# Layer 3's mixer: the even chunks' exponents by one subtraction on GpSimd and one clamp on ScalarE

## The chip, the cores and the metric

One Trainium2 chip, all 8 NeuronCores. An image of the batch goes to two cores; both compute it in full up to the last expert layer, of which each computes its half of the output columns. The metric is the device time in microseconds of the slowest core. In the profile the engines are PE (TensorE, matmuls), PEld (its weight loads), DVE (VectorE), ACT (ScalarE), POOL (GpSimd) and SP (SyncE, whose queue issues DMAs). Each engine works through its own list of instructions in order; between engines there are only semaphores.

## What is computed

The model has four layers: a selective-scan layer, a convolution with computed kernels, an attention layer with experts, and a bidirectional state-space mixer with experts. The change lies in the mixer of layer 3. For each direction and each chunk of tokens, with running sums `Acs` of the step sizes:

```python
Lmat = jnp.exp(_segsum(dAc))          # exp(Acs[l] - Acs[s]) for s <= l, else 0
Y_diag = einsum(Cc, Bc, Lmat, xc)
states = einsum(Bc, decay_st, xc)     # state that a chunk leaves
Y_off  = einsum(Cc, prev, exp(Acs))   # what the earlier chunks' state adds
y = Y_diag + Y_off + xh * D
yg = y * silu(z)
yn = yg * rsqrt(mean(yg * yg) + eps) * norm_w
out = yn @ out_proj
```

`Lmat` is what the change touches: for every pair of tokens of a chunk and every head the kernel needs the exponent of a difference of two running sums. The difference is clamped so that no exponent is positive; the pairs that don't count are taken away later by a mask.

## The kernel before

The mixer handles 4096 tokens in 8 tiles of 512, first forward and then backward, so 16 tiles. A tile has 4 chunks `u` of 128 tokens; `c = 4t + u` counts all 64. Each engine has a list written out by hand in `tile(t, k)`; nothing is scheduled by a program. The names that matter:

- `wide[k]` (SBUF): the running sums of a tile, one row broadcast to all partitions, loaded by SP a tile ahead. Two buffers.
- `seg[u % 2]`: the clamped differences and then their exponents. `seg[0]` (even chunks) lies in PSUM and is shown as `s_seg_ps`, `seg[1]` (odd) in SBUF as `s_seg_sb`.
- `mix[u]` (SBUF, four buffers): VectorE's product of the exponents with the masked `C B`, which TensorE reads as an operand of the y matmuls.
- `xdt`, `xdd`, `cb`, `b_tok`: small products of a chunk; `xdt` and `cb` are VectorE's, `xdd` is GpSimd's.
- `c_fade[u]`: `C` times its own exponent; ScalarE makes the exponent, GpSimd the product ("fade").
- `square`, `square_sum`, the mean matmul (`MS`, onto `k_mean`) and `rstd`: the norm of the tile before.

**ScalarE.** `decays(t, k, u)` makes the exponents of a chunk: four `Relu` (L2577, one per head, since each head has its own bias in `scalar(t, u, RUN)`), the exponent of `c_fade` (L2582) and the exponent of the differences (L2585). In a tile's list stand `decays` of chunks 2 and 3 of this tile, the silus of the next tile (table load, gates, `xs`, `b_t`, `c_t`, table load), `decays` of chunks 0 and 1 of the next tile, with the convolution's first taps (`taken`), the squares of the tile before and its `rstd` between them.

**VectorE.** For each chunk `cb`, `xdt`, `b_tok` and the product `mix` (L2686), then the state update of an earlier chunk (L2699); between them three convolutions of three steps each (L2664), the skip (L2711) and the residual add (L2719). Chunk 3's state update stands in the next tile's list, behind chunk 0's product.

**GpSimd.** For each chunk fade (L2800) and `xdd` (L2791); between them the convolution's edges, the norm's product (L2849), the gates (L2808) and `square_sum` (L2813).

**TensorE.** `chunk_in` (four small matmuls into `turn_ps`) and `chunk_out` (the state matmuls, L2449, and the y matmuls, L2459 and L2462), and one 128x512 fill of a PSUM bank between any two of them. The order in a tile: chunk 0 in, X1, chunk 3 of the tile before out, chunk 1 in, BC, chunk 0 out, Z0, chunk 2 in, OUT, chunk 1 out, Z1, chunk 3 in, MS, X0, chunk 2 out. `chunk_out` waits for `xdd`, `mix`, the fade, and for the state update of the chunk before; MS waits for `square_sum`.

## Time and profile before

Three timed runs: median 2082.85 us, 2080.92 to 2084.97.

| what | us |
|---|---|
| profiled execution, its own time | 2101.28 |
| its span (core 7, the slowest) | 2099.6 |
| spans of the eight cores | 2042.8 to 2099.6 |
| median span of cores 0 to 3, granted clock 0.957 | 2047.9 |
| median span of cores 4 to 7, granted clock 0.919 | 2090.9 |
| PE busy on core 7 | 1873.1 (89%) |
| DVE busy on core 7 | 1578.5 (75%) |
| ACT busy on core 7 | 1239.6 (59%) |
| POOL busy on core 7 | 1163.9 (55%) |

The busy times are sums over the whole program, which is a sequence of stages with different limits. The mixer is one of them: on core 7 its first Relu starts at 1579.3 us and its last at 1939.6. The granted clock is the share of TensorE's full clock that the chip allowed, as a mean over a stretch. A row of the view in order of time has the start, the length (from the first start to the last end, where a row stands for several instructions) and, in brackets, how long the engine had idled before it and what ended the wait.

### The profile page before, as it was taken

What the parts mean: (1) busy time and instruction counts of PE and PEld (TensorE: products, weight loads), DVE (VectorE), ACT (ScalarE), POOL (GpSimd) and SP (SyncE); (2) the same over time, 40 slices, a digit from 0 to 9 for tenths busy, and PEclk for the clock granted to TensorE, in tenths of its full rate; (3) what the DMA queues carried; (4) which work ended last, traced back from release to release, by engine and by line L of the source; (5) the groups of instructions that cost most, each with busy time, mean ns of one, the idle gap of its engine ahead of it and who ended that gap; (6) DMA issues with size and microseconds to landing.
All of it is one profiled execution on the core that took longest, in us unless ns stands there. A gap on an engine that the chain in (4) does not pass through costs nothing. (4 is left out here: it accounts for less than half of the span.)

```text
span 2099.6 us, 23779 instructions; the slowest of 8 cores (2042.8 to 2099.6 us)
## 1 busy us (share of the span) xinstructions
PE 1873.1 (89%) x7006; PEld 858.4 (41%) x7006; DVE 1578.5 (75%) x2159; ACT 1239.6 (59%) x2370; POOL 1163.9 (55%) x815
## 2 busy tenths in 40 slices
PE   8889898988888988879799999997878999999888
PEld 3333333333333333323344444434645555555344
DVE  4899999999999999958688888863036766666231
ACT  5667777777777777523455555541058788887410
POOL 1699999999999999939500000021004555556110
PEclk9999999999999999999899999998987777777778
DMA  4444444444444444300150000005714223321074
GB/s 92 143 161 162 162 162 162 161 162 162 162 162 161 162 162 162 140 1 1 31 194 1 1 1 1 1 1 167 255 42 123 81 83 108 102 81 51 0 232 110
DMA packets 87822, 225.91 MB, mean 108 GB/s; under 512 B 16678, under 2 KB 43022, under 8 KB 69262
## 3 DMA queue, kind: packets, MB, share of 16 engines
q1 hardware_dynamic: 86170, 224.38, 32.7%
q8 instruction: 56, 0.92, 0.2%
q14 instruction: 72, 0.59, 0.1%
q10 hardware_dynamic: 1524, 0.02, 0.0%
HBM read 222.15 MB, written 2.23 MB: 107 GB/s over the span
## 5 line engine op out<-in xcount | busy, mean ns | idle before, releaser
L1172 DVE TENSOR_TENSOR_SCAN m_state<-m_fade_ps,m_carried,m_driven 128x512 f32<-128x512 f32 x512 | 622.2, 1273 | 24.4 <-ACT m_fade_ps L1077 24.4
L1254 POOL TENSOR_TENSOR m_seen<-m_state,m_c_wide 128x1024 f32<-128x1024 f32 x254 | 593.5, 2355 | 27.6 <-DVE m_state L1172 21.7
L951 PE MATMUL m_y_ps<-m_seen,k_ident 128*128 128x512 f32 x1024 | 495.0, 611 | 22.7 <-POOL m_seen L1254 22.4
L1077 ACT ACTIVATE m_fade_ps<-m_dt,m_decay 128x512 f32<-128x512 f32 x512 | 349.4, 690 | 240.2 <-DVE m_state L1172 238.2
L951 PEld LDWEIGHTS m_y_ps<-m_seen,k_ident 128*128 128x128 f32 x1024 | 188.3, 192 | 305.2 <-issue 215.0
L1735 ACT ACTIVATE at_weight<-at_score_ps,aq_below 128x512 f32<-128x512 f32 x256 | 175.9, 687 | 144.5 <-PE at_score_ps L1696 115.7
L1160 DVE TENSOR_TENSOR m_driven<-m_dtu_ps,m_b_wide 128x1024 f32<-128x1024 f32 x192 | 230.5, 1208 | 0.9 <-DVE m_carried L1186 0.9
L240 POOL TENSOR_TENSOR k_x<-k_x,fr_raw 128x512 f32<-128x512 f32 x8 | 12.5, 1557 | 355.3 <-DVE fr_raw L234 355.3
L1747 DVE TENSOR_TENSOR at_w_low<-at_weight,at_w_high 128x512 f16<-128x512 f32 x256 | 177.2, 692 | 8.8
L1220 POOL TENSOR_TENSOR m_driven<-m_dtu,m_b_wide 128x1024 f32<-128x1024 f32 x64 | 150.6, 2353 | 31.4 <-POOLq L274 31.4
L909 PE MATMUL m_pre_ps<-l_normed,m_wconv_t 128*128 128x512 f32 x240 | 127.4, 628 | 28.7 <-ACT m_u L1013 28.7
L1745 DVE CAST at_w_high<-at_weight 128x512 f16<-128x512 f32 x256 | 109.2, 427 | 42.3 <-ACT at_weight L1735 13.2
L2791 POOL TENSOR_TENSOR s_xdd<-s_xdt,b_scalars 128x256 f32<-128x256 f32 x64 | 55.4, 866 | 115.4 <-DVE s_xdt L2678 115.4
L1694 PE MATMUL at_score_ps<-aq_q_low,aq_q_high 128*128 128x512 f16 x256 | 97.7, 382 | 2.8 <-PEq L274 2.8
L1695 PE MATMUL at_score_ps<-aq_q_high,aq_q_low 128*128 128x512 f16 x256 | 97.6, 381 | 0.0
L1696 PE MATMUL at_score_ps<-aq_q_high 128*128 128x512 f16 x256 | 97.5, 381 | 0.0
L1710 PE MATMUL at_out_ps<-at_w_high,aq_v_high 128*128 128x512 f16 x256 | 97.0, 379 | 0.0
L1712 PE MATMUL at_out_ps<-at_w_high,aq_v_low 128*128 128x512 f16 x256 | 97.0, 379 | 0.0
L1715 PE MATMUL at_out_ps<-at_w_low,aq_v_high 128*128 128x512 f16 x256 | 97.0, 379 | 0.0
L2699 DVE SCALAR_TENSOR_TENSOR s_state<-s_state,b_scalars,s_state_ps 128x128 f32<-128x128 f32 x124 | 37.4, 344 | 75.1 <-PE s_y_ps L2462 75.0
L909 PEld LDWEIGHTS m_pre_ps<-l_normed,m_wconv_t 128*128 128x128 f32 x240 | 46.4, 199 | 93.1 <-issue 50.0
L2800 POOL TENSOR_TENSOR s_c_fade<-s_c_fade,s_c_t 128x256 f32<-128x256 f32 x64 | 46.6, 729 | 51.6 <-ACT s_c_fade L2582 51.6
(492 smaller groups left out, 3288.5 us busy)
## 6 DMA issues: line engine op xcount, KB each, us to landing
m_b_wide<-rows_dram SPq DMA_DIRECT2D x64, 1024.0 KB, 7.2
m_c_wide<-rows_dram SPq DMA_DIRECT2D x64, 1024.0 KB, 6.2
f_ring<-in_L_ffn_weight SPq DMA_DIRECT2D x96, 512.0 KB, 12.3
s_wide<-sf_rows SPq DMA_DIRECT2D x8, 1024.0 KB, 6.3
s_wide<-sb_rows SPq DMA_DIRECT2D x8, 1024.0 KB, 6.2
f_ring<-in_L_ffn_weight SPq DMA_DIRECT2D x32, 256.0 KB, 4.3
s_pairs<-sf_rows SPq DMA_DIRECT2D x16, 256.0 KB, 7.1
s_pairs<-sb_rows SPq DMA_DIRECT2D x16, 256.0 KB, 7.0
```

Source lines behind the costliest of these rows:

```text
L909: last = nc.tensor.matmul(pre_ps[:], wconv_t[v][:, h, k, :], normed[:, bass.ds(t * TILE + k, TILE)], start=(k == 0), stop=(ends and t > 0))
L951: nc.tensor.matmul(y_ps[h][:], const.ident[:], seen[:, n % AHEAD, h, :], start=False, stop=(n == NS - 1)).then_inc(y_done, 1)
L1077: nc.scalar.activation(ring_bank(q, n, h)[:], dt[q % 2][:, h, :], ACT.Exp, scale=decay[:, h, n:n + 1]).then_inc(fade_done, 1)
L1160: nc.vector.tensor_tensor(driven[:, s % DRIVES, :, :], dtu_ps[:], b_wide[g % 2][:, s % ROWS, :].unsqueeze(1).to_broadcast([CH, HALVES, TILE]),
L1172: nc.vector.tensor_tensor_scan(state[:, n % AHEAD, h, :], ring_bank(q, n, h)[:], driven[:, s % DRIVES, h, :], carried[q % 2][:, h, n:n + 1 ...
L1220: nc.gpsimd.tensor_tensor(driven[:, s % DRIVES, :, :], dtu[q % 2][:], b_wide[g % 2][:, s % ROWS, :].unsqueeze(1).to_broadcast([CH, HALVES, ...
L1254: nc.gpsimd.tensor_tensor(seen[:, n % AHEAD, :, :], state[:, n % AHEAD, :, :], c_wide[g % 2][:, s % ROWS, :].unsqueeze(1).to_broadcast([CH ...
L1694: nc.tensor.matmul(score_ps[g % SCORES][:], q_high[:, keys], q_low[:, queries], start=True, stop=False)
L1695: nc.tensor.matmul(score_ps[g % SCORES][:], q_low[:, keys], q_high[:, queries], start=False, stop=False)
L1735: nc.scalar.activation(weight[:, g % SLOTS, :], score_ps[g % SCORES][:], ACT.Exp, bias=below[:, 0:1], scale=1.0 / math.sqrt(CH), accum_out ...
L1745: nc.vector.tensor_copy(w_high[:, g % SLOTS, :], weight[:, g % SLOTS, :]).then_inc(w_split, 1)
L1747: nc.vector.tensor_tensor(w_low[:, g % SLOTS, :], weight[:, g % SLOTS, :], w_high[:, g % SLOTS, :], ALU.subtract).then_inc(w_done, 1)
```

## The change

For an even chunk (`u` 0 or 2) the differences are no longer formed inside ScalarE's four `Relu`. GpSimd subtracts the running sums for all four heads in one instruction of 128x512 (`even_gap`, running sum of the pair's one token minus that of the other, the latter broadcast along a row), and ScalarE clamps the result with one `Relu` of 128x512. Odd chunks stay as they were. The subtraction is done half a tile ahead, and its result needs a place until ScalarE reads it: it is put into a `mix` buffer of another chunk, which is free at that time. Chunk 0's lies in `mix[3]` and chunk 2's in `mix[1]` (`gap_at`). So GpSimd waits for TensorE to have read the product that lay there (`y_done`), and VectorE, before it writes the product of chunk 1 or 3, waits for the `Relu` that reads the difference (`gap_done`, two chunks on).

```diff
+        def gap_at(t, u):
+            return mix[0] if t == 0 and u == 0 else mix[3 - u]
...
                     wait_past(act, mix_done, c - 1)
-                    for h in range(HEADS):
-                        last = nc.scalar.activation(seg[u % 2][:, h, :], wide[k][:, way(t).sub(u), h, :], ACT.Relu,
-                                                    bias=scalar(t, u, RUN)[:, h:h + 1], scale=-1.0)
-                    last.then_inc(gap_done, 1)
+                    if u % 2:
+                        for h in range(HEADS):
+                            last = nc.scalar.activation(seg[u % 2][:, h, :], wide[k][:, way(t).sub(u), h, :], ACT.Relu,
+                                                        bias=scalar(t, u, RUN)[:, h:h + 1], scale=-1.0)
+                        last.then_inc(gap_done, 1)
+                    else:
+                        act.wait_ge(even_gap_done, c // 2 + 1)
+                        nc.scalar.activation(seg[u % 2][:], gap_at(t, u)[:], ACT.Relu, scale=-1.0).then_inc(gap_done, 1)
...
                     wait_past(dve, y_done, c - SUBS + 1)
+                    if u == 1 or (u == 3 and t < ALL - 1):
+                        dve.wait_ge(gap_done, c + 2)
                     nc.vector.tensor_tensor(mix[u][:], seg[u % 2][:],
...
+                def even_gap(t, k, u):
+
+                    if u == 0:
+                        pool.wait_ge(wide_loaded[k], 3 * 16 * loads(t, k))
+                    wait_past(pool, y_done, SUBS * (t - 1) + u)
+                    nc.gpsimd.tensor_tensor(gap_at(t, u)[:], wide[k][:, way(t).sub(u), :, :],
+                                            scalar(t, u, RUN).unsqueeze(2).to_broadcast([CH, HEADS, CH]), ALU.subtract
+                                            ).then_inc(even_gap_done, 1)
...
                     if t > 1:
                         norm(t - 2)
+                    if t < ALL - 1:
+                        even_gap(t + 1, 1 - k, 0)
                     fade(t, k, 1)
...
                     leave(t, k, 2)
+                    if t < ALL - 1:
+                        even_gap(t + 1, 1 - k, 2)
                     if t > 0:
                         add_squares(t - 1)
...
                 pool.wait_ge(prepared, 2)
+                even_gap(0, 0, 0)
+                even_gap(0, 0, 2)
                 over_tiles(pool, tile)
```

In GpSimd's list, a tile from its third on, before: the norm's product (`s_y0<-s_y0,s_rstd`), fade and `xdd` of chunk 1, the gates (`s_gate1`), fade and `xdd` of chunk 2, `square_sum`, fade and `xdd` of chunk 3.

```order
L2849 TENSOR_TENSOR s_y0<-s_y0,s_rstd 128x512 x2
L2800 TENSOR_TENSOR s_c_fade1<-s_c_fade1,s_c_t0 128x256
L2791 TENSOR_TENSOR s_xdd1<-s_xdt1,b_scalars 128x256
L2808 TENSOR_TENSOR s_y1<-s_y1,s_gate1 128x512 x2
L2800 TENSOR_TENSOR s_c_fade2<-s_c_fade2,s_c_t0 128x256
L2791 TENSOR_TENSOR s_xdd0<-s_xdt0,b_scalars 128x256
L2813 TENSOR_TENSOR s_square_sum<-s_square 128x512
L2800 TENSOR_TENSOR s_c_fade3<-s_c_fade3,s_c_t0 128x256
L2791 TENSOR_TENSOR s_xdd1<-s_xdt1,b_scalars 128x256
```

The same place now:

```order
L2867 TENSOR_TENSOR s_y0<-s_y0,s_rstd 128x512 x2
L2818 TENSOR_TENSOR s_mix3<-s_wide1,b_scalars 128x512
L2809 TENSOR_TENSOR s_c_fade1<-s_c_fade1,s_c_t0 128x256
L2800 TENSOR_TENSOR s_xdd1<-s_xdt1,b_scalars 128x256
L2826 TENSOR_TENSOR s_y1<-s_y1,s_gate1 128x512 x2
L2809 TENSOR_TENSOR s_c_fade2<-s_c_fade2,s_c_t0 128x256
L2800 TENSOR_TENSOR s_xdd0<-s_xdt0,b_scalars 128x256
L2818 TENSOR_TENSOR s_mix1<-s_wide1,b_scalars 128x512
L2831 TENSOR_TENSOR s_square_sum<-s_square 128x512
L2809 TENSOR_TENSOR s_c_fade3<-s_c_fade3,s_c_t0 128x256
L2800 TENSOR_TENSOR s_xdd1<-s_xdt1,b_scalars 128x256
```

Two rows are new: the subtraction for the next tile's chunk 0, into `s_mix3`, between the norm and chunk 1's fade; and that for chunk 2, into `s_mix1`, between chunk 2's `xdd` and `square_sum`.

In ScalarE's list, before: the last silu of a next tile (`s_c_t1`), the table load behind it, and chunk 0's exponents.

```order
L2567 ACTIVATE s_c_t1<-s_conv 64x512 x2
L2569 ACT_TABLE_LOAD
L2577 ACTIVATE s_seg_ps<-s_wide1,b_scalars 128x128 x4
L2582 ACTIVATE s_c_fade0<-s_pairs1 128x256
L2585 ACTIVATE s_seg_ps<-s_seg_ps 128x512
```

The same place now:

```order
L2573 ACTIVATE s_c_t1<-s_conv 64x512 x2
L2575 ACT_TABLE_LOAD
L2589 ACTIVATE s_seg_ps<-s_mix3 128x512
L2592 ACTIVATE s_c_fade0<-s_pairs1 128x256
L2595 ACTIVATE s_seg_ps<-s_seg_ps 128x512
```

The four `Relu` out of `s_wide1` became one out of `s_mix3`; nothing else moved. The list for chunk 2 differs in the same way, with `s_mix1`. VectorE's and TensorE's lists have the same instructions in the same order; VectorE's only has the two new waits.

## Rows read from the trace of the kernel before

**Rows 1.** Spans of the cores: span, mean granted TensorE clock.

```profile
core 0: 2048.7 us, clock 0.957
...
core 4: 2079.1 us, clock 0.919
...
core 5: 2085.8 us, clock 0.917
...
core 7: 2099.6 us, clock 0.918
```

**Rows 2.** Stages of core 4: range, length, busy PE, PEld, DVE, ACT, POOL, clock, DMA share, GB/s.

```profile
0.00:500.00 500.00, 473.58 (x886) 186.86 (x887) 419.20 (x391) 312.65 (x503) 397.60 (x210) 0.80 0.42 141
...
1560.00:1945.00 385.00, 330.42 (x1708) 198.27 (x1707) 268.32 (x604) 326.43 (x721) 212.98 (x302) 0.94 0.30 91
```

**Rows 3.** Stages of core 7, the mixer.

```profile
1560.00:1945.00 385.00, 352.55 (x1580) 206.21 (x1580) 254.99 (x578) 305.77 (x684) 205.44 (x284) 0.77 0.32 89
```

**Rows 4.** Stages of core 0, two stretches of the mixer.

```profile
1620.00:1640.00 20.00, 17.51 (x82) 9.96 (x83) 15.52 (x34) 15.31 (x36) 12.74 (x18) 0.91 0.28 83
...
1700.00:1720.00 20.00, 17.60 (x100) 10.80 (x99) 15.55 (x36) 18.74 (x43) 13.28 (x19) 1.00 0.41 126
```

**Rows 5.** Core 0, ScalarE in order of time: start, length, instruction, idle before.

```profile
1714.88 0.63 ACT L2594 ACTIVATE s_square<-s_y 128x512 f32<-128x512 f32 x1 [0.54 <-POOL s_y L2808]
...
1721.47 1.28 ACT L2567 ACTIVATE s_c_t<-s_conv 64x512 f32<-64x512 f32 x2
...
1724.06 1.25 ACT L2577 ACTIVATE s_seg_ps<-s_wide,b_scalars 128x128 f32<-128x128 f32 x4
...
1725.66 0.58 ACT L2585 ACTIVATE s_seg_ps<-s_seg_ps 128x512 f32<-128x512 f32 x1
```

**Rows 6.** Core 0, VectorE in order of time.

```profile
1706.40 0.60 DVE L2699 SCALAR_TENSOR_TENSOR s_state<-s_state,b_scalars,s_state_ps 128x128 f32<-128x128 f32 x2
...
1717.14 0.41 DVE L2678 TENSOR_TENSOR s_xdt<-s_turn_ps,b_scalars 128x256 f32<-128x256 f32 x1
...
1720.54 0.68 DVE L2686 TENSOR_TENSOR s_mix<-s_seg_sb,s_cb 128x512 f32<-128x512 f32 x1
...
1723.29 0.60 DVE L2699 SCALAR_TENSOR_TENSOR s_state<-s_state,b_scalars,s_state_ps 128x128 f32<-128x128 f32 x2 [2.06 <-PE s_y_ps L2462]
...
1726.27 0.69 DVE L2686 TENSOR_TENSOR s_mix<-s_seg_ps,s_cb 128x512 f32<-128x512 f32 x1 [1.26 <-ACT s_seg_ps L2585]
...
1726.88 0.60 DVE L2699 SCALAR_TENSOR_TENSOR s_state<-s_state,b_scalars,s_state_ps 128x128 f32<-128x128 f32 x2
```

**Rows 7.** Core 0, GpSimd in order of time.

```profile
1717.63 0.61 POOL L2791 TENSOR_TENSOR s_xdd<-s_xdt,b_scalars 128x256 f32<-128x256 f32 x1 [2.09 <-DVE s_xdt L2678]
...
1718.20 1.27 POOL L2813 TENSOR_TENSOR s_square_sum<-s_square 128x512 f32<-128x512 f32 x1
...
1719.43 0.72 POOL L2800 TENSOR_TENSOR s_c_fade<-s_c_fade,s_c_t 128x256 f32<-128x256 f32 x1
...
1720.58 1.12 POOL L2791 TENSOR_TENSOR s_xdd<-s_xdt,b_scalars 128x256 f32<-128x256 f32 x1 [0.42 <-DVE s_xdt L2678]
```

**Rows 8.** Core 0, TensorE in order of time.

```profile
1719.71 1.12 PE L2416 MATMUL s_pre_ps<-s_square_sum,k_mean 128*128 128x512 f32 x2
...
1725.05 0.61 PE L2449 MATMUL s_state_ps<-s_xdd,s_b_tok 128*128 128x128 f32 x4
...
1726.04 0.66 PE L2462 MATMUL s_y_ps<-s_mix,s_xdt 128*64 128x128 f32 x8
```

**Rows 9.** Core 7, TensorE in order of time.

```profile
1778.63 0.76 PE L2462 MATMUL s_y_ps<-s_mix,s_xdt 128*64 128x128 f32 x8
...
1781.71 1.34 PE L2416 MATMUL s_pre_ps<-s_square_sum,k_mean 128*128 128x512 f32 x2
```

**Rows 10.** Core 0, two square_sum of GpSimd early in the mixer.

```profile
1634.78 1.27 POOL L2813 TENSOR_TENSOR s_square_sum<-s_square 128x512 f32<-128x512 f32 x1
...
1656.77 1.27 POOL L2813 TENSOR_TENSOR s_square_sum<-s_square 128x512 f32<-128x512 f32 x1
```

More of the change, by code:

```diff
@@ L2303, in run_ssd @@
             "normed")
-        cleared = part.sem("cleared")
+        cleared, even_gap_done = part.sems("cleared even_gap_done")
         wide_loaded = part.sems("wide_loaded0 wide_loaded1")
@@ L2374, in over_tiles, with loads @@
                 tile(t, t % 2)
+        def loads(t, k):
+            return (t - k) // 2 + 1
+        def gap_at(t, u):
+            return mix[0] if t == 0 and u == 0 else mix[3 - u]
         def scalar(t, u, kind):
@@ L2585, in decays @@
                     nc.scalar.activation(seg[u % 2][:], seg[u % 2][:], ACT.Exp, scale=-1.0).then_inc(mix_exp, 1)
-                def loads(t, k):
-                    return (t - k) // 2 + 1
                 def squares(r):
```

## The prediction

> **What bounds the kernel now.** I read the spans of the cores first, then the stages by their granted clock, then one tile of the layer 3 mixer engine by engine in order of time. The spans show three kinds of core: core 0 needs 2048.7 us, core 5 2085.8 and core 7, the last, 2099.6 [rows 1]. The stages say why: core 4 (2079.1) loses its time in the first 500 us at a mean granted clock of 0.80, but runs the mixer at 0.94 [rows 1, 2]; core 7 runs the mixer itself at 0.77 [rows 3]. The profiled execution took 2101.28 us (core 7's span and 1.68 around it), the median of the three timed runs is 2082.85, which is 18.43 lower and close to cores 4 and 5. So I take the timed runs to be set by a core whose mixer runs mostly at the upper of the clock's two levels (2.4 GHz), work the change out on core 0, which shows such a mixer undisturbed (clock 1.00 in a 20 us stretch of it [rows 4]), and keep core 7's case as a rival.
>
> In that stretch ScalarE is busy 18.74 of 20.00 us, TensorE 17.60, VectorE 15.55, GpSimd 13.28 [rows 4]. By busy shares ScalarE bounds the mixer. The order of time says otherwise. A tile takes from VectorE's state update at 1706.40 to the same update at 1726.88 [rows 6], that is 20.48 us. One way between the two is this **first ring**: VectorE runs from 1706.40 to chunk 2's xdt (1717.14 + 0.41 = 1717.55); GpSimd's xdd starts at 1717.63 and square_sum follows, 1718.20 to 1719.47 [rows 7]; TensorE's mean matmul starts at 1719.71, 0.24 later, and TensorE then works its list down to chunk 3's last y matmuls, 1726.04 + 0.66 = 1726.70 [rows 8]; the state update starts at 1726.88. The only looseness is 0.24 in front of the mean matmul and 0.18 in front of the update. The **second ring** goes through ScalarE: its last silu ends at 1721.47 + 1.28 = 1722.75, a table load and four Relus follow, then the fade's and the gap's exponents [rows 5]; VectorE's product of chunk 0 waits 1.26 for them and starts at 1726.27, and the update follows directly at 1726.88 [rows 6]. So two rings close on one update within 0.18 us of each other, and shortening ScalarE's alone is worth 0.18 at most.
>
> **The change part by part.**
>
> *ScalarE loses three instructions in 32 of 64 chunks.* Four Relus of 128x128 take 1.25 together; one of 128x512 is not in the trace, its nearest row is the square of the same shape at 0.63 [rows 5]. That is 0.62 per even chunk, 1.24 per tile, but by the paragraph above it is worth almost nothing by itself: ScalarE arrives sooner, and TensorE's y matmuls arrive when they did.
>
> *GpSimd gains two subtractions of 128x512 a tile.* Such an operation with the scalar broadcast along a row is not in the trace. From above: the plain one of this size takes 1.27 (square_sum), and twice the half-sized xdd, which broadcasts its scalar in the same way, is 1.22 when xdd takes 0.61. From below: the half-sized plain fade takes 0.72, so a fixed part is 2 x 0.72 - 1.27 = 0.17, and 2 x 0.61 - 0.17 = 1.05 [rows 7]. I take 1.15. With a collision it would be 1.27 + 0.51 = 1.78, 0.51 being what xdd grows to in its other form, 1.12 against 0.61 [rows 7]: that one starts at 1720.58, beside a VectorE product of 1720.54 that reads s_seg_sb [rows 6].
>
> *The second subtraction (for chunk 2 of the next tile) stands between xdd and square_sum*, on the first ring. square_sum ends 1.15 later; 0.24 of it is looseness, less some 0.06 that a signal takes (xdd started 0.08 after xdt ended), so the mean matmul moves by 0.97, and with it everything behind it in TensorE's order: the X0 matmul, chunk 2's output, chunk 0's input, X1 and chunk 3's output. At the update another 0.10 of the 0.18 is looseness. Net 0.87 per tile (0.77 with 1.05, 0.99 with 1.27, 1.50 with 1.78). Nothing else in the ring gets shorter: VectorE's way from 1706.40 to 1717.55 contains no product that waits for ScalarE's even chunk, since those were ready.
>
> *The first subtraction (for chunk 0 of the next tile) stands in front of chunk 1's fade*, and so before xdd and the gates, on which ScalarE's squares wait (0.54 before the second one [rows 5]). It lengthens GpSimd's list there by 1.15, while ScalarE's Relu releases that list 0.62 sooner: net 0.53, less than 0.87, so it is hidden as long as no collision comes on top.
>
> *VectorE's product of chunk 3 now waits for the next tile's chunk 0 Relu*, since both use one product buffer. Before, it ran at 1720.54 [rows 6]. Now it can't start before the Relu ends: 1724.06 + 0.63 = 1724.69 [rows 5]. What is queued behind it on VectorE: chunk 2's state update (0.60), then cb, xdt and b_tok of the next tile's chunk 0. The product's 0.60 and the update bring VectorE to 1724.73 + 0.60 + 0.60 = 1725.93. TensorE waits for that update before chunk 3's state matmuls, which ran at 1725.05 [rows 8]: they slip by 0.93, the y end to 1727.63, the next update to about 1727.73, which is 0.85 late. So the second ring grows by the same amount as the first. The two lie beside each other, and the longer counts: they don't add.
>
> *VectorE's product of chunk 1* waits for the Relu of chunk 2, which has its new place well before that product; I cost it at nothing, and if ScalarE were 0.5 late there the product's wait would add as much. The loads of the wide rows are needed by GpSimd half a tile sooner than by ScalarE; they are issued a tile ahead, so I cost that at nothing too.
>
> One rule of the Trainium skill is weighed here. The row: xdd takes 0.61 in one place and 1.12 in another [rows 7], the longer beside a product whose two inputs both lie in SBUF [rows 6]. The Trainium skill, GPSIMD Engine Reference, section 1 (Specifications), says that GpSimd shares its SBUF interfaces with VectorE and is held up by VectorE instructions with two SBUF inputs. The trace agrees, by 0.51. By that rule the first subtraction or the fade behind it meets chunk 1's product, and 0.53 becomes 1.04, above 0.87: the sum would be 14 x 1.04 = 14.6 us instead of 12.2.
>
> **The sum.** The sixteen tiles have a subtraction and a square_sum in one list in 14 of them (tiles 1 to 14). 14 x 0.87 = 12.2 us; start and end of the mixer I cost at nothing (one subtraction in front of ScalarE's first Relu, one Relu less in the last tile). Against the profile's own execution: core 5 would go from 2085.8 to 2098.0, still under core 7, so 2101.28 would hardly move; against the median: 2082.85 + 12.2 = **2095 us**. With the bounds 0.77 and 1.50 it is 2093.6 to 2103.9.
>
> **The rivals.**
>
> *ScalarE bounds after all: faster.* Place: ScalarE between the squares and the next product. If the rings have more looseness than the records show, each of about 31 even chunks gives back 0.62: 19.2 us, 2064. For it: 18.74 of 20.00 busy and the product's wait of 1.26. Against it: the 0.18 that separates TensorE's arrival from ScalarE's. It decides if the subtraction costs less than 0.24 + 0.18 = 0.42, less than half of any row near it.
>
> *The slowest core is one like core 7: no change.* There TensorE is slower and the looseness larger. Its y matmuls of chunk 1 end at 1778.63 + 0.76 = 1779.39; the second subtraction has to wait for these (it overwrites chunk 1's product), then 1.05 to 1.27 and square_sum's 1.27 give 1781.7 to 1781.9, and the mean matmul started at 1781.71 [rows 9]. 0.0 to 0.3 a tile, 2083 to 2087. For it: core 7 is the last core of the profile. Against it: the timed runs lie 18 us below it.
>
> *The granted clock falls in the mixer: slower still.* In core 0's first mixer tiles the clock isn't full (0.91 from 1620 to 1640), and a tile there, from one square_sum at 1634.78 to the next at 1656.77, takes 21.99 [rows 4, 10], 1.51 more than the steady 20.48. These tiles have the same work. After the change TensorE idles about 0.97 more per tile, in front of the mean matmul. If the clock falls to its lower level (1.2 GHz) for a part of every second tile, 7 x 1.51 = 10.6 more, 2106; in every tile 2117; I give it 2110. Against it: the same core then runs for hundreds of us at 1.00 with the idle time that it has. The Trainium skill, TensorE: Matmul & The Clock Gate, Part 1, states that the slower clock is the default state and that activity releases it, which speaks for this rival.
>
> **How the numbers follow.** Forecast 0.42 (2092 to 2099), core 7's case 0.25, falling clock 0.23, ScalarE's gain 0.10. About 0.2%, 4.2 us, is what a measurement of this kernel tells from no change. Faster: ScalarE's case, 0.10. Within 0.2% (up to 2087.0): most of core 7's case, 0.20. Slower: 0.70. The range 2081 to 2114 holds the forecast, core 7's case and the falling clock up to two tiles in three, and leaves out the gain and the rest of the falling clock.
>
> **What would show it.** Right: on a core with full clock, a tile of 21.2 to 21.5 us; a wait of TensorE's mean matmul for square_sum of 0.7 to 1.0 per tile that is not there now; VectorE's product of chunk 3 waiting some 4 us (1720.54 to 1724.7) for the Relu; the Relu at 0.6 and the subtraction at 1.05 to 1.27; ScalarE's busy time in 20 us falling to about 17 with longer waits for the gates. Wrong: a tile at or under 20.4 us (the rings were loose, ScalarE bound), a tile at 22 or more with granted clock under 1.00 (the clock), or core 7's kind of core last with no longer tile.

## The result, and the profile after

The changed kernel takes 2109.45 us in the median; against the kernel before, timed beside it, the ratio is 1.0114 (95% interval 1.0087 to 1.0142), or about 24 us more. (Medians here contain executions that something outside the kernel disturbed; the ratios and their intervals leave these out.) It is slower, by about twice what was forecast.

The profiled execution took 2110.2 us. The spans of three of its cores, which answer to [rows 1]:

```profile
core 0: 2067.9 us, clock 0.952
...
core 5: 2108.3 us, clock 0.932
...
core 7: 2099.0 us, clock 0.935
```

Core 0's span grew by 19 us and core 5's by 22. I read core 0, on which the prediction was worked out. Its tiles, taken from one `square_sum` to the next (columns: range, length, busy PE, PEld, DVE, ACT and POOL, granted clock, DMA share, GB/s):

```profile
1747.57:1768.57 21.00, 18.47 (x103) 11.20 (x104) 15.55 (x36) 16.95 (x36) 15.04 (x23) 1.00 0.21 58
1768.57:1791.51 22.94, 19.66 (x100) 11.20 (x100) 16.39 (x38) 19.23 (x41) 15.09 (x23) 0.93 0.45 144
1791.51:1812.74 21.23, 18.46 (x103) 11.18 (x104) 15.85 (x36) 16.82 (x35) 15.03 (x22) 1.00 0.16 44
1812.74:1835.67 22.93, 19.64 (x100) 11.29 (x99) 16.33 (x37) 19.24 (x40) 15.08 (x22) 0.93 0.44 144
```

Before, such a tile was 20.48 long at a granted clock of 1.00 [rows 4, 6]. In this stretch a tile at 1.00 is 21.0 to 21.2 now, and every second tile has a mean clock of 0.93 and is 22.9; the six tiles ahead of the stretch take 22.3 to 23.8, at 0.86 to 0.92. Two things happened, then: the tile became longer at full clock, and the clock no longer stays at its upper level. Over core 0's mixer from 1640 to 1900 us the mean clock went from 0.99 to 0.93.

The waits that the prediction named are there. GpSimd on core 0, chunk 2's `xdd`, the new subtraction and `square_sum`, which answer to [rows 7]:

```profile
1811.17 0.61 POOL L2800 TENSOR_TENSOR s_xdd<-s_xdt,b_scalars 128x256 f32<-128x256 f32 x1 [2.08 <-DVE s_xdt L2685]
1811.74 1.04 POOL L2818 TENSOR_TENSOR s_mix<-s_wide,b_scalars 128x512 f32<-128x512 f32 x1
1812.74 1.27 POOL L2831 TENSOR_TENSOR s_square_sum<-s_square 128x512 f32<-128x512 f32 x1
```

TensorE on core 0: Z0 and OUT in a tile with a fall of the clock, OUT in the next tile without one, and the mean matmul (answers to [rows 8]):

```profile
1781.70 1.12 PE L2422 MATMUL s_pre_ps<-b_xh,b_sbin_w 128*128 128x512 f32 x2 [0.93 <-DVE s_conv L2671]
...
1785.28 3.63 PE L2422 MATMUL s_pre_ps<-s_y,b_sfout_w 128*128 128x512 f32 x4 [1.47 <-DVE s_conv L2671]
...
1807.84 1.95 PE L2422 MATMUL s_pre_ps<-s_y,b_sbout_w 128*128 128x512 f32 x4 [1.47 <-DVE s_conv L2671]
...
1814.07 1.13 PE L2422 MATMUL s_pre_ps<-s_square_sum,k_mean 128*128 128x512 f32 x2 [0.75 <-POOL s_square_sum L2831]
```

The mean matmul waits 0.75 for `square_sum` (0.37 in every second tile). TensorE has idled 1.47 us in front of OUT both times, but once its four matmuls take 3.63 and once 1.95: the fall sits there. The clock on core 0 up to that OUT, and from just behind its start (columns as above):

```profile
1782.00:1785.20 3.20, 1.81 (x7) 0.63 (x5) 3.13 (x7) 0.50 (x1) 3.15 (x4) 1.00 0.00 0
1785.50:1788.80 3.30, 3.30 (x5) 1.24 (x5) 3.19 (x8) 2.92 (x8) 1.21 (x3) 0.50 0.00 0
```

It is so on every core: all 57 falls to the clock's lower level that the profile shows on the eight cores from 1660 to 1900 us begin within the idle time in front of OUT or at most 1.1 us behind its end. VectorE on core 0, chunk 3's product and the state update behind it (answers to [rows 6]); ahead of them ScalarE's Relu of the next tile's chunk 0:

```profile
1817.63 0.60 ACT L2589 ACTIVATE s_seg_ps<-s_mix 128x512 f32<-128x512 f32 x1
```

```profile
1818.36 0.69 DVE L2695 TENSOR_TENSOR s_mix<-s_seg_sb,s_cb 128x512 f32<-128x512 f32 x1 [4.19 <-ACT s_seg_ps L2589]
1818.97 0.60 DVE L2708 SCALAR_TENSOR_TENSOR s_state<-s_state,b_scalars,s_state_ps 128x128 f32<-128x128 f32 x2
```

The product waits 4.19 us for that Relu, as forecast. The questions for the experiments are which of the new waits makes the tile longer, and whether the falling clock is a consequence of the change, of something in TensorE's list, or of chance.

### The profile page after: what moved, and what is told of

Its sections match the earlier page's. It is cut to its first block and busy times, and to the rows that moved or that the text cites. A ratio compares the mean times of both kernels' runs of the same rounds, so it can differ in the third digit from the quotient of the medians.

```text
span 2108.3 us, 23777 instructions; the slowest of 8 cores (2067.9 to 2108.3 us)
## 1 busy us (share of the span) xinstructions
PE 1857.8 (88%) x7006; PEld 844.2 (40%) x7006; DVE 1578.1 (75%) x2159; ACT 1218.4 (58%) x2274; POOL 1189.2 (56%) x847
## 5 line engine op out<-in xcount | busy, mean ns | idle before, releaser
L1254 POOL TENSOR_TENSOR m_seen<-m_state,m_c_wide 128x1024 f32<-128x1024 f32 x254 | 594.6, 2363 | 27.4 <-DVE m_state L1172 21.5
L1694 PE MATMUL at_score_ps<-aq_q_low,aq_q_high 128*128 128x512 f16 x256 | 103.5, 404 | 2.8 <-PEq L274 2.8
L1695 PE MATMUL at_score_ps<-aq_q_high,aq_q_low 128*128 128x512 f16 x256 | 103.4, 404 | 0.0
L1696 PE MATMUL at_score_ps<-aq_q_high 128*128 128x512 f16 x256 | 103.3, 404 | 0.0
L1710 PE MATMUL at_out_ps<-at_w_high,aq_v_high 128*128 128x512 f16 x256 | 102.8, 402 | 0.0
L1715 PE MATMUL at_out_ps<-at_w_low,aq_v_high 128*128 128x512 f16 x256 | 102.8, 402 | 0.0
L1712 PE MATMUL at_out_ps<-at_w_high,aq_v_low 128*128 128x512 f16 x256 | 102.8, 402 | 0.0
L2800 POOL TENSOR_TENSOR s_xdd<-s_xdt,b_scalars 128x256 f32<-128x256 f32 x64 | 47.2, 738 | 54.6 <-DVE s_xdt L2685 54.3
L900 PE MATMUL m_pre_ps<-l_normed,m_wgate_t 128*128 128x512 f32 x60 | 34.3, 654 | 38.2 <-ACT m_gate L1038 25.3
```

What stands on the lines that cost most here:

```text
L1254: nc.gpsimd.tensor_tensor(seen[:, n % AHEAD, :, :], state[:, n % AHEAD, :, :], c_wide[g % 2][:, s % ROWS, :].unsqueeze(1).to_broadcast([CH ...
L1694: nc.tensor.matmul(score_ps[g % SCORES][:], q_high[:, keys], q_low[:, queries], start=True, stop=False)
L1695: nc.tensor.matmul(score_ps[g % SCORES][:], q_low[:, keys], q_high[:, queries], start=False, stop=False)
```

## The experiments

### The second subtraction behind square_sum

```
                     leave(t, k, 2)
-                    if t < ALL - 1:
-                        even_gap(t + 1, 1 - k, 2)
                     if t > 0:
                         add_squares(t - 1)
+                    if t < ALL - 1:
+                        even_gap(t + 1, 1 - k, 2)
                     fade(t, k, 3)
```

> Edit: in the changed kernel the second subtraction (for the next tile's chunk 2) stands behind square_sum in GpSimd's list instead of ahead of it; all else stays. The tile is read between two square_sum on a stretch at granted clock 1.00: 20.48 us before, 21.23 after. First ring alone carries the loss: tile 20.5 to 20.7, the mean matmul no longer waits for square_sum, and the time falls by 14 x 0.6 to 0.7 = 8 to 10 us from after. Second ring (chunk 3's product waits for the next tile's Relu of chunk 0) carries at least as much: tile stays at 21.1 to 21.3, though the mean matmul waits no more, and the time stays within 4 us of after. Clock theory (the new idle of TensorE in front of the mean matmul lets the granted clock fall): tiles of 0.86 and 0.93 become rarer here than after, the time falls by 10 to 16 us more than the tile length gives. Clock a matter of the chip and not of this wait: as many such tiles as after.

Measured: ratio 1.0085 (1.0067 to 1.0103). Core 0's mixer:

```profile
1640.00:1900.00 260.00, 226.06 (x1184) 134.37 (x1183) 192.00 (x429) 213.74 (x440) 178.13 (x245) 0.95 0.32 101
```

The mean matmul no longer waits, and yet tiles at 1.00 are 21.6 to 22.1 long, longer than any of the forecasts. So the first ring alone did not set the tile. Falls remain (0.95), with no idle time at all in front of the mean matmul: that wait is not what lets the clock fall. How much of the tile was the second ring's and how much the clock's after-effect could not be read here.

### Chunk 3's product without its wait

```
         def gap_at(t, u):
-            return mix[0] if t == 0 and u == 0 else mix[3 - u]
+            return mix[u // 2]
...
-                    if u == 1 or (u == 3 and t < ALL - 1):
+                    if u == 1:
                         dve.wait_ge(gap_done, c + 2)
...
-                    wait_past(pool, y_done, SUBS * (t - 1) + u)
+                    wait_past(pool, y_done, SUBS * (t - 1) + u // 2 + 1)
```

> Edit: in the changed kernel the difference of chunk 0 goes to product buffer 0 and that of chunk 2 to product buffer 1, so that chunk 3's product no longer waits for the next tile's Relu of chunk 0; both subtractions stay where they are. First ring: tile at clock 1.00 stays at 21.1 to 21.3, the mean matmul still waits for square_sum, and the time stays within 4 us of after. Second ring as the one that sets the tile: tile 20.5 to 20.8, time 6 to 10 us under after. Both rings of equal length, as forecast (0.87 and 0.85): tile 21.1 to 21.3 here and also in the run that undoes the first alone. Clock theory: tiles with clock 0.86 to 0.93 as many as after, since the mean matmul's wait stays.

Measured: ratio 1.0163 (1.0145 to 1.0181), slower than the changed kernel. On core 0 tiles alternate between 21.53 at 1.00 and 22.84 at 0.93; on cores 2 to 7 nearly every tile is 23.7 to 24.1 long, at 0.86. Core 5:

```profile
1700.00:1900.00 200.00, 172.86 (x821) 102.65 (x820) 140.56 (x306) 148.58 (x307) 127.82 (x169) 0.85 0.31 85
```

Taking the wait away did not shorten the tile, which agrees with two rings of about equal length. It made the clock worse, which no theory had foretold. One thing besides the wait is different in front of OUT: TensorE idles 1.76 us there on core 0 instead of 1.47, because VectorE's product of chunk 1, which stands ahead of the convolution that OUT waits for, takes 0.98 instead of 0.68 (last section).

### Neither ring

This has the edits of the last two runs together.

> Edit: both of the above, the second subtraction behind square_sum and chunk 3's product without its wait; what is left of the change is the first subtraction ahead of chunk 1 on GpSimd, the second behind square_sum, and the single clamp on ScalarE. The two rings carry all of the loss at clock 1.00: tile 20.4 to 20.6. The first subtraction is not hidden (its 1.04 us less the 0.5 us of slack in front of the gates): tile 20.9 to 21.1. Clock theory by waits: clock 1.00 in as many tiles as before, and 2083 to 2090 us. Clock not a matter of these waits: tiles at 0.86 to 0.93 as many as after, and 2094 to 2102 us.

Measured: ratio 1.0087 (1.0071 to 1.0103). Core 0's mixer:

```profile
1640.00:1900.00 260.00, 229.45 (x1166) 138.62 (x1164) 188.17 (x414) 209.11 (x431) 176.28 (x239) 0.91 0.32 98
```

Both waits are gone from the trace and the time is still 18 us over before. Hardly a tile of core 0 is free of falls, and most are 22.1 to 23.7 long; TensorE idles 1.76 us in front of OUT here too. That the clock is the reason is shown below, where the same kernel with the clock held is 1.0007 times the kernel before.

### Both subtractions at the end of the tile

```
                     fade(t, k, 3)
                     leave(t, k, 3)
+                    if t < ALL - 1:
+                        even_gap(t + 1, 1 - k, 0)
+                        even_gap(t + 1, 1 - k, 2)
```

The two earlier places go, and the buffers are those of the last two runs.

> Edit: both subtractions stand at the end of a tile on GpSimd, behind chunk 3's part, where it waits for the next tile's first fade; their buffers are products 0 and 1, and chunk 3's product does not wait for a Relu. Rings theory with the subtractions hidden in that idle time: tile at clock 1.00 of 20.3 to 20.5, 2079 to 2086 us if the clock is as before. ScalarE theory (it would have been the bound, and its saved clamp shows once nothing else waits): tile 19.9 to 20.2 and 2076 to 2080. Rival: the subtractions come too late there, since ScalarE's Relu of chunk 0 stands early in its list and waits for them: tile 21 or more, and the Relu waits for GpSimd in the waits of ScalarE.

Measured: ratio 1.0018 (1.0006 to 1.0030). On core 0:

```profile
1640.00:1900.00 260.00, 229.99 (x1248) 138.81 (x1246) 201.25 (x448) 223.26 (x463) 192.42 (x260) 0.97 0.34 105
```

The tile is 20.42 wherever no fall is near, and the Relu's waits for GpSimd are 0.8 us in all from 1640 to 1900. Where the subtractions stand decides nearly everything. ScalarE's saved 0.62 per even chunk shows as 0.06 of a tile. But on core 0, as on cores 1, 2, 4 and 5, the clock still falls once in the middle of the mixer, and two tiles there take 23.2 and 22.0.

### The kernel before, with its first ring lengthened

Nothing of the change; two subtractions of 128x128 that nobody reads stand ahead of `square_sum`.

```
+                def pad_out(t, u):
+                    for h in range(2):
+                        nc.gpsimd.tensor_tensor(pad[h][:], way(t).upto[:].unsqueeze(1).to_broadcast([CH, 1, CH]),
+                                                scalar(t, u, RUN)[:, 2 * h:2 * h + 1].unsqueeze(2).to_broadcast([CH, 1, CH]),
+                                                ALU.subtract)
...
                     if t > 0:
+                        pad_out(t, 2)
                         add_squares(t - 1)
```

> Edit: the kernel before with nothing of the change, but with two small subtractions (128x128 each, some 0.3 to 0.4 us apiece, into a buffer nobody reads) on GpSimd ahead of square_sum. It lengthens the first ring alone by 0.6 to 0.8 us. Ring theory: the tile at clock 1.00 grows by what the ring grows less its slack of 0.4: 20.7 to 20.9, and that alone would be 2086 to 2089 us. Clock theory, now in the form that the falls belong to tiles longer than 20.48 whatever makes them longer, while TensorE's two idle gaps in front of Z0 and OUT stay the same: many tiles at 0.85 to 0.93 and 2096 to 2104 us. Rival, that the falls come from the changed kernel's own waits or from the subtractions' traffic: clock 1.00 in as many tiles as before.

Measured: 2094.01 us, from one execution, which is too few for a ratio; its spans are 2083.5 to 2092.3. That lies between the two forecasts, 2086 to 2089 for the ring alone and 2096 to 2104 with the clock. GpSimd on core 0, two tiles' `square_sum` and what stands ahead of the first:

```profile
1748.88 0.61 POOL L2792 TENSOR_TENSOR s_xdd<-s_xdt,b_scalars 128x256 f32<-128x256 f32 x1 [2.09 <-DVE s_xdt L2679]
1749.45 0.76 POOL L2813 TENSOR_TENSOR s_pad<-b_sfupto,b_scalars 128x128 f32<-128x128 f32 x2
1750.16 1.27 POOL L2820 TENSOR_TENSOR s_square_sum<-s_square 128x512 f32<-128x512 f32 x1
...
1771.12 1.27 POOL L2820 TENSOR_TENSOR s_square_sum<-s_square 128x512 f32<-128x512 f32 x1
```

TensorE's mean matmul in the first of them, and the clock of core 0's mixer:

```profile
1751.49 1.12 PE L2417 MATMUL s_pre_ps<-s_square_sum,k_mean 128*128 128x512 f32 x2 [0.46 <-POOL s_square_sum L2820]
```

```profile
1640.00:1900.00 260.00, 229.50 (x1182) 137.89 (x1182) 191.33 (x427) 229.45 (x514) 167.97 (x246) 0.93 0.35 102
```

`square_sum` starts 0.71 later behind `xdd` (1.28 against 0.57 in [rows 7]), the mean matmul 0.53 later, and the tile is 20.96 long, 0.48 more. So the first ring is a ring, with the looseness that was forecast. And the mixer's clock falls to 0.93 as in the changed kernel, with none of the changed kernel's instructions. The kernels so far whose tile at full clock is longer than 20.48 (20.96 here, 21.5 and more in the others) all have many falls, and each that begins from 1660 to 1900 us, on any core, begins in the idle time in front of OUT or at most 1.4 us behind it; at 20.42 they are few, and at 20.48 core 0 had them at the mixer's start and end only.

### Filling TensorE's two idle gaps

In all of these kernels TensorE idles 0.93 us in front of Z0 and 1.47 in front of OUT (1.76 in the two without chunk 3's wait), waiting for VectorE's convolution. The next runs put matmuls of no use there, whose results are overwritten.

```
+                def fill_in(t, n):
+                    for _ in range(n):
+                        nc.tensor.matmul(y_ps[0][:, chunk(way(t).sub(3), CH)], const.ident[:], const.ident[:], start=True, stop=True)
...
                     if after_this:
+                        fill_in(t, 3)
                         prepare(t, "Z0", t + 1, 1 - k)
                     chunk_in(t, k, 2)
                     if t > 1:
+                        fill_in(t, 5)
                         project
```

In the kernel before:

> Edit: the kernel before, with matmuls of no use (3 and 5 of 128x128, about 0.22 us each) in TensorE's two idle gaps of each tile, in front of Z0 and of OUT. If filling the gaps costs nothing: tile 20.5 as before and 2080 to 2084 us; if the few tiles of 22 to 24 at the mixer's start go to clock 1.00, 2078 to 2082. Rival: the fillers delay Z0 or OUT, since the gap ends when the DVE conversion has freed the bank and their queue must drain first: tile 20.7 or more, 2087 or more.

Measured: ratio 0.9991 (0.9977 to 1.0004). The tile is 20.49, clock 1.00:

```profile
1640.00:1900.00 260.00, 257.08 (x1480) 164.50 (x1478) 202.09 (x454) 244.23 (x548) 169.81 (x238) 1.00 0.38 112
```

The fillers cost nothing, and the few falls that they remove there are worth at most what this measurement can tell from zero.

With both subtractions at the tile's end:

> Edit: both subtractions at the end of the tile on GpSimd (as in the run of that name) and the fillers in TensorE's two gaps. Clock theory: tile 20.42 everywhere, no fall in the middle of the mixer, 2078 to 2083 us, faster than that run's 2086.5. Rival, the falls have nothing to do with the gaps: as many falls as in that run and 2085 to 2090.

Measured: ratio 0.9963 (0.9948 to 0.9979), median 2074.65 us: faster than the kernel before and than the changed one, and 3 us below its forecast. On core 0, GpSimd's two subtractions together, and the mixer:

```profile
1716.94 2.03 POOL L2824 TENSOR_TENSOR s_mix<-s_wide,b_scalars 128x512 f32<-128x512 f32 x2
```

```profile
1640.00:1900.00 260.00, 254.88 (x1490) 163.77 (x1487) 202.19 (x456) 223.62 (x464) 198.38 (x261) 1.00 0.32 96
```

In the changed kernel:

> Edit: the changed kernel with the same fillers in TensorE's two gaps in front of Z0 and OUT; its rings and waits stay. Clock theory: granted clock 1.00 in nearly all tiles, each of 21.2 to 21.3, and 2092 to 2096 us, which would be the rings' share alone (14 x 0.75 = 10.5 over before), the rest of the 26 being the clock's. Rival, the falls come from the new waits at the mean matmul or from the chip whatever TensorE does: alternating tiles of 21.2 and 22.9 as after, 2105 to 2112. Rival, the rings alone cost it all: 2105 to 2112 with clock 1.00.

Measured: ratio 1.0059 (1.0038 to 1.0080), about 12 us over before. Two of core 0's tiles:

```profile
1713.55:1735.16 21.61, 20.51 (x118) 12.79 (x118) 16.03 (x37) 17.93 (x38) 15.06 (x22) 1.00 0.22 67
1735.16:1756.78 21.62, 20.51 (x118) 12.79 (x118) 16.03 (x37) 17.95 (x38) 15.05 (x23) 1.00 0.41 123
```

On no core is a fall left from 1660 to 1900 us, and core 0's tiles there are 21.5 to 21.6 long, against 21.2 to 21.3 forecast. That is the changed kernel's tile when the clock is left alone; the 21.0 to 21.2 after a fall were tiles that caught up. The mean matmul still waits 0.75 for `square_sum`, so it is TensorE's idle time at Z0 and OUT that matters for the clock, not the new wait. The changed kernel is 1.0114 / 1.0059 = 1.0055 times this one: some 11 us of its 24 are the clock's and some 12 the longer tile's, the first known to about 7 us and the second to about 4. Thirteen tiles of core 5, the changed kernel's last core, from its first `square_sum` to its fourteenth, agree: 270.1 us before, 280.7 in this kernel and 294.8 in the changed one.

### The rings with the clock held

With the fillers, the edits of the first three runs can be read without falls.

> Edit: the changed kernel with the second subtraction behind square_sum, and with the fillers in TensorE's two gaps, so that the granted clock stays at 1.00 and the tile can be read without falls (21.60 us with all of the change and the fillers, 20.49 for the kernel before with them). Second ring as long as the first: tile 21.4 to 21.6 and 2090 to 2095 us. First ring alone sets the tile: 20.5 to 20.9 and 2080 to 2085.

> Edit: the changed kernel with its differences in product buffers 0 and 1, so that chunk 3's product waits for no Relu, with the fillers. First ring as long as the second: tile 21.4 to 21.6 and 2090 to 2095 us, the mean matmul waiting 0.7 to 1.0 for square_sum. Second ring alone sets the tile: 20.5 to 20.9 and 2080 to 2085.

> Edit: both of these and the fillers; the first subtraction stays ahead of chunk 1 on GpSimd, the second behind square_sum. Rings theory: without both the tile is within 0.1 of the 20.42 of both subtractions at the tile's end, 2076 to 2080 us. Theory that the first subtraction is not hidden (GpSimd's norm, the subtraction, the gates, ScalarE's squares and exponents, the state update, back to the norm): tile 20.8 to 21.1, 2081 to 2087.

Measured, in that order: ratios 1.0083 (1.0061 to 1.0104), 1.0051 (1.0033 to 1.0070) and 1.0007 (0.9995 to 1.0019). The first is above its forecast of time by 7 us, with the tile as forecast; its interval overlaps that of the filled changed kernel. On its last core, core 6, the thirteen tiles take 280.9 us, no more than there, so what it has over lies outside of these tiles. The third, 20.72 in the table below, lies between its two forecasts (up to 20.52, and 20.8 to 21.1). Two `square_sum` of GpSimd on core 0, one tile apart, in the run with the second subtraction behind:

```profile
1788.69 1.27 POOL L2837 TENSOR_TENSOR s_square_sum<-s_square 128x512 f32<-128x512 f32 x1
1810.30 1.27 POOL L2837 TENSOR_TENSOR s_square_sum<-s_square 128x512 f32<-128x512 f32 x1
```

The same without the third product's wait, and the first subtraction of that kernel:

```profile
1713.05 1.27 POOL L2837 TENSOR_TENSOR s_square_sum<-s_square 128x512 f32<-128x512 f32 x1
...
1725.04 1.04 POOL L2824 TENSOR_TENSOR s_mix<-s_wide,b_scalars 128x512 f32<-128x512 f32 x1 [0.86 <-PE s_y_ps L2468]
...
1734.58 1.27 POOL L2837 TENSOR_TENSOR s_square_sum<-s_square 128x512 f32<-128x512 f32 x1
```

And with neither:

```profile
1724.93 1.26 POOL L2837 TENSOR_TENSOR s_square_sum<-s_square 128x512 f32<-128x512 f32 x1
...
1745.65 1.27 POOL L2837 TENSOR_TENSOR s_square_sum<-s_square 128x512 f32<-128x512 f32 x1
```

All at clock 1.00, so the tile's lengths make a table of two by two:

| tile, us | chunk 3's product waits | it doesn't |
|---|---|---|
| second subtraction ahead of `square_sum` | 21.60 | 21.53 |
| behind it | 21.61 | 20.72 |

Either ring alone lengthens the tile by 0.81 (21.53 - 20.72) or 0.89 (21.61 - 20.72), and both together by 0.88: they lie beside each other. The column without the wait has two blemishes: the first subtraction now waits for chunk 0's y matmuls (0.86 above; that happens in every tile of the run with the second subtraction ahead, and twice in twelve tiles of the other), and VectorE's products of odd chunks take longer (below). So part of the 0.81 may be theirs. What remains without either ring is 20.72, 0.24 over the kernel before and 0.30 over 20.42, where both subtractions stand at the end.

### Only the longer gap filled

The changed kernel with `fill_in(t, 5)` in front of OUT alone.

> Edit: the changed kernel with the fillers in front of OUT alone (5 matmuls in the idle time of 1.47 us), the idle 0.93 us in front of Z0 left as it is. Clock theory, the longer gap decides: granted clock 1.00 nearly everywhere, tile 21.6, 2092 to 2097 us, as with both gaps filled. Both gaps count together: falls remain in some tiles, 2097 to 2107. Rival, only the gap in front of Z0 matters: tiles alternate as after, 2106 to 2111.

Measured: ratio 1.0087 (1.0059 to 1.0115), which overlaps that of both gaps filled; the median, 2100.54 us, lies in the range that was forecast for remaining falls. The trace shows none in these tiles: behind the first tile every tile of core 0 is 21.5 to 21.6 long, no core has a fall from 1660 to 1900 us, and

```profile
1650.00:1900.00 250.00, 227.66 (x1285) 140.08 (x1284) 185.66 (x416) 205.36 (x427) 172.87 (x240) 1.00 0.34 101
```

Filling the longer gap is enough to hold the clock there. Filling only the gap in front of Z0, or putting the same matmuls at another place of the tile, was not tried.

## Why the prediction was right or wrong

**What came of the forecast.** 2095 us were forecast, 2092 to 2099; 2109 came, where the rival of the falling clock stood. Most signs of being right are in the traces: the mean matmul's wait of 0.75, the product's of 4.19, the Relu at 0.60, the subtraction at 1.04, and longer waits for the gates (2.97 for the first square in the filled changed kernel). The tile with the clock held is 21.60, just above the 21.2 to 21.5 that were named. And one sign of being wrong is there too, a tile of 22 or more at a granted clock under 1.00.

**The subtraction's price: near its lower bound.** It takes 1.04 (1.03 to 1.05 throughout), where 1.15 was taken between 1.05 and 1.27. The Relu takes 0.60, as its nearest row said.

**The first ring: right.** With 1.05 the forecast gave 0.77 per tile. The mean matmul waits the 0.75 that was named, and the padded kernel before shows the forecast's looseness: 0.71 more on GpSimd became 0.53 at the mean matmul. The run with this ring alone is 1.05 over the kernel before (21.53 - 20.48), but VectorE's product of chunk 1, which stands on the same ring, takes 0.97 there instead of 0.68; without these 0.29 it is 0.76.

**The second ring: right that it exists and that the two don't add, not in its way.** 0.85 was forecast, 0.89 came over the kernel with neither ring, 0.88 for both. But the forecast let the Relu start where it had started before, and in the trace the first subtraction moves it (next paragraph); over the kernel before, this ring alone is 1.12 (21.61 - 20.49, both filled). That 0.85 and 0.89 agree is luck in part. Chunk 1's product does not wait, as forecast: chunk 3's, once a tile, is VectorE's only wait for a Relu of an even chunk in the filled changed kernel.

**Which core is last: right.** In the changed kernel no core's mixer is held at 0.77 as core 7's was [rows 3], and core 5 is last with a mixer at 0.89.

**"Hidden as long as no collision comes": wrong.** The first subtraction was set beside the rings, as net 0.53 against 0.87, and so at nothing. ScalarE and GpSimd of the filled changed kernel on core 0 show that it lies on the second ring: with the wait of chunk 3's product, GpSimd's list and ScalarE's close a ring of their own. GpSimd, in order of time:

```profile
1721.11 0.61 POOL L2806 TENSOR_TENSOR s_xdd<-s_xdt,b_scalars 128x256 f32<-128x256 f32 x1 [0.67 <-DVE s_xdt L2691]
...
1723.00 2.52 POOL L2873 TENSOR_TENSOR s_y<-s_y,s_rstd 128x512 f32<-128x512 f32 x2
...
1725.46 1.05 POOL L2824 TENSOR_TENSOR s_mix<-s_wide,b_scalars 128x512 f32<-128x512 f32 x1
1726.46 0.73 POOL L2815 TENSOR_TENSOR s_c_fade<-s_c_fade,s_c_t 128x256 f32<-128x256 f32 x1
...
1727.24 1.12 POOL L2806 TENSOR_TENSOR s_xdd<-s_xdt,b_scalars 128x256 f32<-128x256 f32 x1
...
1728.33 2.50 POOL L2832 TENSOR_TENSOR s_y<-s_y,s_gate 128x512 f32<-128x512 f32 x2
```

and ScalarE behind it:

```profile
1730.86 0.63 ACT L2607 ACTIVATE s_square<-s_y 128x512 f32<-128x512 f32 x1 [0.55 <-POOL s_y L2832]
1731.40 1.26 ACT L2590 ACTIVATE s_seg_sb<-s_wide,b_scalars 128x128 f32<-128x128 f32 x4
...
1738.75 1.28 ACT L2581 ACT_TABLE_LOAD   x1
1740.05 0.60 ACT L2595 ACTIVATE s_seg_ps<-s_mix 128x512 f32<-128x512 f32 x1
```

From the norm's product at 1723.00 the subtraction, fade, `xdd` and gates follow one another without a pause, the square starts as the gates end, and ScalarE runs without a pause to the Relu. From the norm to the Relu this takes 17.05; before it took 16.09 (1707.97 to 1724.06), so nearly the whole 1.04 stands here. Then VectorE's product of chunk 3 and state update wait for the Relu, chunk 0's `xdt` comes behind them, and GpSimd's `xdd` waits 0.67 for that `xdt` (first row above), where before it followed the fade directly. From the Relu's start to the norm this takes 4.57 (from 1718.43), against 4.38 before (from 1703.59), although the Relu itself is 0.65 shorter. The two parts make 21.62 and 20.47, which are the tiles.

Without either ring the first subtraction still costs something. GpSimd on core 0 in that run, the fade of chunk 0 and the first subtraction:

```profile
1731.99 0.72 POOL L2815 TENSOR_TENSOR s_c_fade<-s_c_fade,s_c_t 128x256 f32<-128x256 f32 x1 [3.09 <-ACT s_c_fade L2598]
...
1737.10 1.04 POOL L2824 TENSOR_TENSOR s_mix<-s_wide,b_scalars 128x512 f32<-128x512 f32 x1
```

The fade waits for ScalarE, GpSimd then runs without a pause to the gates (1739.81 to 1742.31), the second square starts at 1742.34, and ScalarE runs without a pause to the next exponent that a fade waits for. On this way the subtraction adds 1.04, the Relu takes off 0.65, and 0.11 was slack before (chunk 1's fade ended at 1711.17 and its `xdd` started at 1711.28): an estimate of 0.28, where 20.72 - 20.48 = 0.24 came. So the 0.24 is what the forecast's net 0.53 came to. This is read from the order of time; taking the first subtraction alone out of the tile wasn't tried.

The Trainium skill (GPSIMD Engine Reference, section 1, Specifications) had been weighed for a dearer first subtraction through a collision with VectorE over the shared SBUF interface. Here the subtraction never took more than 1.05, and chunk 1's `xdd`, beside VectorE's product, takes 1.12 in the filled changed kernel as it did before (at 1711.28): the dearer case did not come.

**ScalarE's saving worth 0.18 at most: right.** With the subtractions out of the way the tile is 20.42 against 20.49, both filled: 0.07.

**The clock: the forecast's largest miss, and the rival's number.** The forecast kept the clock at 1.00; the rival of the falling clock was put at 2110 with a chance of 0.23, and 2109 is what came. The argument against it was that core 0 runs for hundreds of us at 1.00 with the idle time that it has. That step failed: the padded kernel before has the same two gaps and falls to 0.93.

But the rival's own cause was wrong too. It blamed the new idle time in front of the mean matmul; the run with neither ring has none of it and falls to 0.91, and the filled changed kernel has all of it and stays up. Its price was read from the wrong tile: the tile of 21.99 on core 0 of the kernel before [rows 10] ran at full clock,

```profile
1634.78:1656.77 21.99, 19.59 (x115) 11.96 (x113) 16.12 (x38) 19.27 (x44) 13.45 (x21) 1.00 0.25 73
```

and the low clock lies in the tile ahead of it, 23.97 long at 0.80. (Its sum for every tile, 2117, should be 2116.) In the changed kernel a pair of alternating tiles costs 21.23 + 22.93 - 2 x 21.60 = 0.96 more than without a fall, and core 5's thirteen tiles cost 14 more. So it is luck that 2110 was so near.

The cause that the runs show is the old idle time in front of OUT, in a tile whose length has changed: the falls begin there, and filling it ends them. The Trainium skill (TensorE: Matmul & The Clock Gate, Part 1) states that the slower clock is the default and activity releases it; the runs agree, since useless matmuls alone brought core 0 from 0.93 back to 0.99. Why a tile of 20.48 with the same gaps nearly always escapes, and one of 20.96 to 21.6 does not, remains open.

**The sum.** 12.2 us were forecast for the tile. At full clock the tile grew by 21.60 - 20.48 = 1.12, or 14 x 1.12 = 15.7 us: 0.88 over the kernel with neither ring, and the 0.24 that had been costed at nothing. The filled run's time gives some 12 for the same, within its interval of 8 to 17. The clock came on top with some 11 by the ratios, or 14 on core 5.

## What to carry to other kernels

Two or three waits that close a loop of equal length hide each other, so undo them together as well as singly, and put an added operation where its engine idles before asking whether the operation it replaces was worth removing. A kernel tuned to one period can owe its clock to that period: when an edit changes the loop's length, look at the granted clock tile by tile, and where TensorE has an idle gap beside the critical path, a few useless matmuls in it can hold the clock at no cost that these runs can tell. Separate the clock from the waits first; with falls in the trace the length of a tile can't be read.

## What was not expected of the hardware

VectorE also loses time beside GpSimd, not only GpSimd beside VectorE. Its product of an odd chunk, with both inputs in SBUF, takes 0.68 in the kernel before [rows 6]. In the run with neither ring and the gaps filled, where GpSimd's fade is already under way when the product starts, GpSimd and then VectorE on core 0:

```profile
1738.10 0.73 POOL L2815 TENSOR_TENSOR s_c_fade<-s_c_fade,s_c_t 128x256 f32<-128x256 f32 x1
1738.78 1.06 POOL L2806 TENSOR_TENSOR s_xdd<-s_xdt,b_scalars 128x256 f32<-128x256 f32 x1
```

```profile
1738.39 0.98 DVE L2701 TENSOR_TENSOR s_mix<-s_seg_sb,s_cb 128x512 f32<-128x512 f32 x1
...
1747.99 1.16 DVE L2701 TENSOR_TENSOR s_mix<-s_seg_sb,s_cb 128x512 f32<-128x512 f32 x1
```

The product takes 0.98 for chunk 1 and 1.16 for chunk 3, and GpSimd's `xdd` that starts beside it 1.06; `xdd` takes 0.61 without such a product beside it, and took 1.12 at this place before. The product of an even chunk, with one input in PSUM, stays at 0.68.
